# Attention that computes its scores once: probabilities turned by TensorE, sums taken from the turned copies, and another step order

## The chip, the cores and the metric

The kernel runs on all 8 cores of one Trainium2 chip. Each core computes two of the 16 sequences and exchanges nothing with the others. The metric is the device time of one execution in microseconds, taken from the slowest core.

## The reference, cut to what matters

```
x: 16 sequences of 256 tokens x 128 channels, fp32; 16 heads of 8 channels
L0 attention:  q, k = (semantic 4 channels, geometric 4 channels with rotary), a null key and null value per head
               scores = qs.ks / sqrt(4) + qg.kg / sqrt(4); causal mask, -1e9 above the diagonal; softmax; @ v; @ wo
L1 attention:  q, k, v = x @ qkv + bias; scores = q.k / sqrt(8) + bias(head, distance), causal; softmax; @ v; @ proj
ffn0, ffn1:    8 experts, top 2 by a gate, hidden 256 (ffn0: square of relu, no biases) or 512 (ffn1, with biases)
order (macaron): x += half of ffn0, attention 0, half of ffn0, half of ffn1, attention 1, half of ffn1
```

The softmax divides each head's exp(score - row's largest score) by the sum over the row.

## The kernel before

A core works on two **streams**, s0 and s1, each one sequence of 256 rows in two tiles of 128. Each stream passes six stages: ffn0, attn0, ffn0, ffn1, attn1, ffn1. All arithmetic of weight is in fp32 accuracy: the FFNs split every operand in a high and a low part (x_hi, x_lo, h_hi, h_lo, up_hi, up_lo and so on) and add three products of 128x256 for each (L227 to L229 up, L251 to L257 down), 1152 such matmuls in a launch. h_lo is computed by one of three routes: on POOL (ACT writes h by L338, POOL subtracts by L356), on DVE from ACT's h (L394), or on DVE alone (L397). `LO_EVERY = (2, 4)` sets how often DVE takes it in ffn0 and ffn1.

The **order** is written out. For each engine there are generators, one for each stream and one or two for the preparation of weights, tables and constants. A string of digits in `TURNS` says which generator issues its next step. The queue of an engine is strictly in order: a step that waits holds up what stands behind it on that engine, of the other stream too. So an attention of one stream interleaves with FFN work of the other where the strings have it so.

The **attention** of a stream, with four PSUM banks of its own:

- k and q are staged (k_stage, q_stage), turned by eight 128x128 matmuls against a unit matrix (L528) and copied to kT and qT, 32 partitions for a head, of which 24 rows carry the three parts of the fp32 accuracy.
- First scores, rows of queries on partitions: L538 and L539 per head, 24 rows by 128 or 256 keys, one bank of four per head. DVE adds the mask or the bias table and takes the row's largest value (L726, `tensor_tensor_reduce`, its full output thrown away as `junk`); one small carrier copy (L723) ahead of it for two heads.
- DVE places the maxima as two more rows in q_stage, TensorE turns q_stage again (L548), ACT copies (L630) to q2T.
- Second scores, keys on partitions, maxima already subtracted by the two more rows: L566 and L567, 26 rows. In attn1 DVE adds the bias table_k (L790, L791). ACT takes exp of both tiles of keys in one instruction of 384 columns (L646) into probs. In attn0 POOL zeroes the masked triangle (`affine_select`).
- Values: probs times v and a column of ones (L510, four heads at a time, 32x256 and 32x128), which gives the sums too. Copy to oT (L597), turned back (L578), division, projection (L583, L588).

A "head" below is one head of one stream; one attention stage of both streams has 32 of them. The names of the trace leave out stream numbers: `s_banks` is the PSUM of either stream.

Of the kernel before, what the change touches and what calls it, by code (L numbers as in the profile page):

```python
# [70 lines left out]
class Link:  # L71
# [5 lines left out]
    def __call__(self, instruction):  # L77
# [1097 lines left out]
```

## Time and profile before

| | |
|---|---|
| time, median of 3 runs | 333.35 us (330.57 to 333.71) |
| the profiled execution | 332.49 us; its slowest core, 6, spans 330.7 us |
| spans of the 8 cores | 325.0 to 330.7 us |
| busy on core 6 | PE 271.7, DVE 243.0, ACT 194.4, POOL 134.2 us |
| mean granted TensorE clock, 8 cores | 0.842 to 0.867 |

The trace is of core 6. Engines are PE (TensorE; PEld its weight loads), DVE, ACT, POOL and SP. A busy share says how much an engine did and not that it was waited for; times of start are microseconds from the start of the span. The median of the runs lies 0.9 us above the profiled execution.

### The profile page before, as it was taken

The page shows a single profiled execution, that of the slowest core. Times are in us where ns is not written, and L with a number is a line of the kernel's source. Part 1 is how long each engine was busy: PE and PEld are TensorE (multiplying, and loading weights), DVE is VectorE, ACT ScalarE, POOL GpSimd, SP SyncE. Part 2 cuts the span into 40 slices and gives each one's busy share as a digit, 9 for nine tenths or more (in the row PEclk, how much of TensorE's full clock was granted, in tenths as well). Part 3 has the DMA queues.
Part 4 walks back from the last instruction along what each step waited for, and adds up shares of the span by engine and source line. Part 5 has one row for each costly group of instructions (what it writes and reads, how often), then busy time and mean ns, then how long its engine had stood idle before and what let it go on. Part 6 is the DMA issues. An engine that isn't in the chain of part 4 may idle for free.

```text
span 330.7 us, 5990 instructions; the slowest of 8 cores (325.0 to 330.7 us)
## 1 busy us (share of the span) xinstructions
PE 271.7 (82%) x1992; PEld 227.4 (69%) x1992; DVE 243.0 (73%) x856; ACT 194.4 (59%) x387; POOL 134.2 (41%) x182
## 2 busy tenths in 40 slices
PE   2242499878698978978899979997979799999996
PEld 1132398746475646967899959985646568999995
DVE  4669988678980157568798876788776887698773
ACT  4417598844077424847778467741761266867872
POOL 1006956861067521304166556643000103563763
PEclk9999999996555595879999989999755559999999
DMA  7999800000000000000039998000000000000000
GB/s 152 228 242 307 179 10 1 2 2 0 0 3 2 0 0 2 1 2 1 0 59 122 119 126 89 1 3 1 2 0 1 2 0 1 2 2 1 19 1 18
DMA packets 15688, 14.07 MB, mean 43 GB/s; under 512 B 1504, under 2 KB 13608, under 8 KB 15656
## 3 DMA queue, kind: packets, MB, share of 16 engines
q1 hardware_dynamic: 15656, 13.68, 23.9%
q8 instruction: 16, 0.26, 0.4%
q14 instruction: 16, 0.13, 0.1%
HBM read 12.36 MB, written 1.31 MB: 41 GB/s over the span
## 4 chain that ended last, share of the span: by engine, by line
PE 64%; DVE 22%; ACT 4%; issue 4%; SPq 3%; DMA 2%; POOL 0%; DVEq 0%; POOLq 0%
PE s_banks L227 6%; PE s_banks L510 6%; PE s_banks L228 6%; PE s_banks L229 6%; PE s_banks L257 6%; PE s_banks L251 5%; PE s_banks L252 5%; PE s_banks L566 4%; DVE s_junk L726 4%; PE s_banks L517 2%; PE s_banks L237 2%; PE s_banks L538 2%; DVE s_wparts L442 2%; PE s_banks L578 2%; SPq L963 2%
## 5 line engine op out<-in xcount | busy, mean ns | idle before, releaser
L356 POOL TENSOR_TENSOR s_h_lo<-s_h,s_h_hi 128x512 fp32r<-128x512 f32 x56 | 73.2, 1312 | 85.8 <-ACT s_h L338 79.7
L333 ACT ACTIVATE s_h_hi<-s_scaled 128x512 fp32r<-128x512 f32 x96 | 60.4, 632 | 24.4 <-DVE s_scaled L384 18.0
L384 DVE SCALAR_TENSOR_TENSOR s_scaled<-s_banks,b,s_wb 128x256 f32<-128x256 f32 x128 | 55.0, 476 | 14.9 <-PE s_banks L229 11.8
L227 PE MATMUL s_banks<-s_x_hi,ffn_up_hi 128*128 128x256 f32 x192 | 62.4, 325 | 3.0 <-DVE s_scaled L379 1.2
L228 PE MATMUL s_banks<-s_x_lo,ffn_up_hi 128*128 128x256 f32 x192 | 56.8, 296 | 0.0
L229 PE MATMUL s_banks<-s_x_hi,ffn_up_lo 128*128 128x256 f32 x192 | 56.7, 295 | 0.0
L251 PE MATMUL s_banks<-s_h_hi,ffn_down_hi 128*128 128x256 f32 x192 | 51.4, 289 | 0.0
L252 PE MATMUL s_banks<-s_h_hi,ffn_down_lo 128*128 128x256 f32 x192 | 50.1, 283 | 0.0
L338 ACT ACTIVATE s_h<-s_scaled 128x512 f32<-128x512 f32 x76 | 47.1, 620 | 0.0
L227 PEld LDWEIGHTS s_banks<-s_x_hi,ffn_up_hi 128*128 128x128 f32 x192 | 39.8, 207 | 5.1 <-DVE s_scaled L379 1.5
L257 PE MATMUL s_banks<-s_h_lo,ffn_down_hi 128*128 128x256 f32 x192 | 39.9, 289 | 0.8 <-DVE s_h_lo L394 0.5
L228 PEld LDWEIGHTS s_banks<-s_x_lo,ffn_up_hi 128*128 128x128 f32 x192 | 39.5, 206 | 0.4 <-issue 0.3
L229 PEld LDWEIGHTS s_banks<-s_x_hi,ffn_up_lo 128*128 128x128 f32 x192 | 39.4, 205 | 0.0
L251 PEld LDWEIGHTS s_banks<-s_h_hi,ffn_down_hi 128*128 128x128 f32 x192 | 36.7, 191 | 0.2
L252 PEld LDWEIGHTS s_banks<-s_h_hi,ffn_down_lo 128*128 128x128 f32 x192 | 36.7, 191 | 0.0
L257 PEld LDWEIGHTS s_banks<-s_h_lo,ffn_down_hi 128*128 128x128 f32 x192 | 29.7, 191 | 2.5 <-DVE s_h_lo L394 1.1
L159 POOL TENSOR_TENSOR s_vare<-s_mv,first 128x2 f32<-128x2 f32 x12 | 2.5, 208 | 59.9 <-DVE s_mv L140 59.9
L379 DVE SCALAR_TENSOR_TENSOR s_scaled<-s_banks,s_wb 128x512 f32<-128x512 f32 x32 | 21.2, 684 | 7.5 <-PE s_banks L229 4.7
L538 PE MATMUL s_banks<-s_kT,s_qT 24*128 24x128 f32 x64 | 17.2, 401 | 7.6 <-DVE s_top L726 7.5
L726 DVE CUSTOM_DVE_ANT_0 s_junk<-s_banks,mask,s_null_s 128x128 bf16<-128x128 f32 x64 | 22.9, 411 | 0.0
L566 PE MATMUL s_banks<-s_q2T,s_kT 26*128 26x256 f32 x64 | 20.4, 544 | 2.5 <-ACT s_oT L597 1.2
L304 ACT COPY s_wb<-s_banks 128x512 f32<-128x512 f32 x32 | 18.5, 582 | 6.5 <-PE s_banks L237 6.3
(159 smaller groups left out, 542.6 us busy)
## 6 DMA issues: line engine op xcount, KB each, us to landing
ffn_up_raw<-in_up SPq DMA_DIRECT2D x4, 512.0 KB, 11.1
ffn_down_raw<-in_down SPq DMA_DIRECT2D x4, 512.0 KB, 12.4
table_k<-curves_dram SPq DMA_DIRECT2D x16, 128.0 KB, 7.8
table_q<-curves_dram SPq DMA_DIRECT2D x16, 128.0 KB, 10.7
ffn_up_raw<-in_up SPq DMA_DIRECT2D x4, 256.0 KB, 6.7
ffn_down_raw<-in_down SPq DMA_DIRECT2D x4, 256.0 KB, 7.9
curves_dram<-s_curves SPq DMA_DIRECT2D x4, 256.0 KB, 13.0
wqkv<-in_wqkv SPq DMA_DIRECT2D x2, 192.0 KB, 3.9
```

Source lines behind the costliest of these rows:

```text
L227: mm(u, f.up_hi[:, k, :], m.x_hi[:, :], start=True, stop=False)
L228: mm(u, f.up_hi[:, k, :], m.x_lo[:, :], start=False, stop=False)
L229: last = mm(u, f.up_lo[:, k, :], m.x_hi[:, :], start=False, stop=True)
L251: mm(y, f.down_hi[:, k, :], h, start=k == 0, stop=False)
L252: mm(y, f.down_lo[:, k, :], h, start=False, stop=False)
L257: q = mm(y, f.down_hi[:, k, :], h, start=False, stop=last and i == 1 and f.b2 is None)
L333: nc.scalar.activation(m.h_hi[:, j % NH, :], m.scaled[:, j % NS, :], rounded).then_inc(s.hi_full, 1)
L338: nc.scalar.activation(m.h[:, j % NH, :], m.scaled[:, j % NS, :], rounded).then_inc(s.h_full, 1)
L356: nc.gpsimd.tensor_tensor(m.h_lo[:, j % NH, :], m.h[:, j % NH, :], m.h_hi[:, j % NH, :].bitcast(fp32), ALU.subtract).then_inc(s.lo_pool, 1)
L384: i = v.scalar_tensor_tensor(out=m.scaled[:, j % NS, k * T:(k + 1) * T], in0=s.ps[:, j % NU, k * T:(k + 1) * T], scalar=f.b1[:, 2 * j + k: ...
L566: mm(o[:, 0:T], w.kT[rows, j, 0:P], w.q2T[rows, j, 0:T], start=True, stop=True)
L726: i = v.tensor_tensor_reduce(out=w.junk[:, h % NJ, lo:hi], in0=s.ps[:, h % 4, lo:hi], in1=f.bias_q(h, t), scale=1.0, scalar=least, op0=ALU ...
```

## The change

Each head's scores are computed once, queries on partitions, with the sign turned (the factor on q and the bias curves are negated). DVE adds mask or table and takes the row's **lowest** value, and its full output is now kept: it goes to `probs` in SBUF, in fp32. ACT takes exp in place, one instruction for each tile of queries, with the lowest value as bias per row and scale -1. TensorE then turns the three 128x128 blocks of a head into one PSUM bank of the stream (bank 1 for heads 0 to 11, then bank 0), a copy of 128x384 brings them to `pT`, on DVE for the odd heads and on ACT for the even ones, and the values read pT. Scores alternate between banks 2 and 3. The maxima's rows, their turning, q2T, the second scores, table_k and its addition, and POOL's triangles are gone; so are half of the bias curves and 16 of the 32 loads of tables. `LO_EVERY` becomes (2, 2), by which DVE computes h_lo itself in 9 of the 16 steps of an ffn1 stage and not in 5. All four strings of TURNS are new.

```
-LO_EVERY = (2, 4)
+LO_EVERY = (2,2)
+NSC, NPT = 4, 8
+TURN_HEADS_BANK_0 = 12
+EVAC_DVE = (1,3,5,7)
 TURNS = { "vector": (
-        "003303333303312323331122100301003030100000001110001111101011100111000101000110000010000111010111011111111111"
+        "003303330333333333021100332012120110101010110100001101001110001011001100011000101000111000111000111001000111"
...
+def copied_by_dve(h):
+    return h % 8 in EVAC_DVE
+def wait_turned(eng, s, b, h):
+    for sem, dve in ((s.pT_act, False), (s.pT_dve, True)):
+        total = sum(copied_by_dve(x) == dve for x in range(H))
+        up_to = sum(copied_by_dve(x) == dve for x in range(h + 1))
+        if up_to:
+            eng.wait_ge(sem, total * b + up_to)
+def copy_turned(eng, copy, s, b, h):
+    eng.wait_ge(s.pT_psum, H * b + h + 1)
+    if h >= NPT:
+        eng.wait_ge(s.pv_done, SETS * b + (h - NPT) // HPS + 1)
+    copy(w.pT[:, h % NPT, :], s.ps[:, turned_bank(h), 0:HC]).then_inc(s.pT_dve if copied_by_dve(h) else s.pT_act, 1)
...
 def attn_pe(...):
+    def scores(h):
+        if h >= 2:
+            pe.wait_ge(s.s1_read, H * b + h - 1)
+        rows, o = slice(SLOT * r, SLOT * r + KQ), s.ps[:, 2 + h % 2, :]
+        mm(o[:, 0:P], w.qT[rows, j, 0:P], w.kT[rows, j, 0:P], start=True, stop=True)
+        mm(o[:, P:HC], w.qT[rows, j, P:T], w.kT[rows, j, 0:T], start=True, stop=True).then_inc(s.s1_full, 1)
+    def turn(h):
+        pe.wait_ge(s.p_ready, H * b + h + 1)
+        if h == TURN_HEADS_BANK_0:
+            pe.wait_ge(s.o_copied, 2 * b + 1)
+        elif h:
+            wait_turned(pe, s, b, h - 1)
+        for at in range(0, HC, P):
+            i = tr(s.ps[:, turned_bank(h), at:at + P], w.probs[:, h % NSC, at:at + P], g.ident[:, :])
+        i.then_inc(s.pT_psum, 1)
     for h in range(H):
+        if h + 2 < H:
+            yield
+            scores(h + 2)
+        yield
+        turn(h)
+        if h % HPS == 0 and h:
             yield
             values(h // HPS - 1)
-    (maxima turned, L548; second scores, L566 and L567)
...
 attn_act:
+    for h in range(H + 1):
+        if h < H:
+            yield
+            act.wait_ge(s.s1_read, H * b + h + 1)
+            for t, (lo, hi) in enumerate(((0, P), (P, HC))):
+                p = w.probs[:, h % NSC, lo:hi]
+                i = nc.scalar.activation(p, p, ACT.Exp, bias=w.top[:, t, h:h + 1], scale=-1.0)
+            i.then_inc(s.p_ready, 1)
+        if h and not copied_by_dve(h - 1):
+            yield
+            copy_turned(act, nc.scalar.copy, s, b, h - 1)
...
 attn_dve:
-    def maxima(h):
-        if h % 2 == 0:
-            dve.wait_ge(s.s1_full, H * b + h + 2)
-            v.tensor_copy(w.dve_carrier[:, h % 4:h % 4 + 1], g.eps[:, 0:1])
+    def lowest(h):
+        dve.wait_ge(s.s1_full, H * b + h + 1)
+        if h >= NSC:
+            dve.wait_ge(s.pT_psum, H * b + h - NSC + 1)
+        v.tensor_copy(w.dve_carrier[:, h % 4:h % 4 + 1], g.eps[:, 0:1])
         for t, (lo, hi) in enumerate(((0, P), (P, HC))):
-            i = v.tensor_tensor_reduce(out=w.junk[:, h % NJ, lo:hi], in0=s.ps[:, h % 4, lo:hi], in1=f.bias_q(h, t), scale=1.0,
-                                       scalar=least, op0=ALU.add, op1=ALU.max, accum_out=w.top[:, t, h:h + 1])
+            i = v.tensor_tensor_reduce(out=w.probs[:, h % NSC, lo:hi], in0=s.ps[:, 2 + h % 2, lo:hi], in1=f.bias_q(h, t), scale=1.0,
+                                       scalar=most, op0=ALU.add, op1=ALU.min, accum_out=w.top[:, t, h:h + 1])
         i.then_inc(s.s1_read, 1)
+        lowest(h)
+        if h >= 2 and copied_by_dve(h - 2):
+            yield
+            copy_turned(dve, v.tensor_copy, s, b, h - 2)
-        v.tensor_tensor(out[:, 0:T], s2[:, 0:T], f.bias_k(h, T), ALU.add)
-        v.tensor_tensor(out[:, T:HC], s2[:, T:HC], f.bias_k(h, P), ALU.add)
```

The new order shows in three places. On DVE in the first FFN, before: s1_wparts belongs to the gate of stream 1 (its small steps end here), s0_scaled is the first weighing of stream 0's hidden activations, and L978, L976 are low parts of weights.

```order
L445 TENSOR_TENSOR s1_w<-s1_w,s1_wparts 128x16
L442 CAST s1_wparts<-s1_w 128x6x8
L379 SCALAR_TENSOR_TENSOR s0_scaled<-s0_banks,s0_wb 128x512 x2
L978 TENSOR_TENSOR ffn0_up_lo<-ffn0_up_raw,ffn0_up_hi 128x256
L394 TENSOR_TENSOR s0_h_lo<-s0_h,s0_h_hi 128x512
L379 SCALAR_TENSOR_TENSOR s1_scaled<-s1_banks,s1_wb 128x512
L379 SCALAR_TENSOR_TENSOR s0_scaled<-s0_banks,s0_wb 128x512 x2
L976 TENSOR_TENSOR ffn0_down_lo<-ffn0_down_raw,ffn0_down_hi 128x256
```

And now, the rows from stream 0's first weighing on; L1000 to L1005 prepare the bias curves.

```order
L374 SCALAR_TENSOR_TENSOR s0_scaled<-s0_banks,s0_wb 128x512
L1000 TENSOR_REDUCE s1_distance<-s1_rel 128x16
L131 BN_STATS s1_bn<-s1_x 128x6 x2
L135 BN_AGGR s1_mv<-s1_bn 128x2 x2
L142 TENSOR_SCALAR s1_xn<-s1_x,s1_mv 128x128 x2
L374 SCALAR_TENSOR_TENSOR s0_scaled<-s0_banks,s0_wb 128x512
L389 TENSOR_TENSOR s0_h_lo<-s0_h,s0_h_hi 128x512
L945 TENSOR_TENSOR ffn0_down_lo<-ffn0_down_raw,ffn0_down_hi 128x256
L947 TENSOR_TENSOR ffn0_down_lo<-ffn0_down_raw,ffn0_down_hi 128x256
L1004 TENSOR_SCALAR s1_curves<-s1_banks 16x129
L1005 TENSOR_SCALAR s1_curves<-s1_banks 16x127
```

The weighing of stream 0, which stood behind stream 1's gate, now stands ahead of stream 1's normalisation and gate.

On ACT in the first FFN, before: s0_wb and s1_wb are the gate's weights spread over partitions, s1_wT is stream 1's gate turned, and the casts make the high parts of ffn1's weights.

```order
L304 COPY s0_wb<-s0_banks 128x512
L969 CAST ffn1_up_hi<-ffn1_up_raw 128x1024
L969 CAST ffn1_down_hi<-ffn1_down_raw 128x1024
L969 CAST ffn1_up_hi<-ffn1_up_raw 128x1024
L969 CAST ffn1_down_hi<-ffn1_down_raw 128x1024
L969 CAST ffn1_up_hi<-ffn1_up_raw 128x1024
L969 CAST ffn1_down_hi<-ffn1_down_raw 128x1024
L321 COPY s1_wT<-s1_banks 72x256
L333 ACTIVATE s0_h_hi<-s0_scaled 128x512
L338 ACTIVATE s0_h<-s0_scaled 128x512
```

And now:

```order
L309 ACTIVATE s1_gexp<-s1_banks,s1_rstd 128x8 x2
L316 COPY s1_wT<-s1_banks 72x256
L299 COPY s0_wb<-s0_banks 128x512
L938 CAST ffn1_up_hi<-ffn1_up_raw 128x1024
L299 COPY s1_wb<-s1_banks 128x512
L328 ACTIVATE s0_h_hi<-s0_scaled 128x512
L333 ACTIVATE s0_h<-s0_scaled 128x512
L938 CAST ffn1_down_hi<-ffn1_down_raw 128x1024
L938 CAST ffn1_up_hi<-ffn1_up_raw 128x1024
```

The six casts for ffn1 that stood ahead of the copy of stream 1's gate (L321) now stand behind it (L316) and alternate with ffn0's activations.

On PE in attn0, before, well into the second scores:

```order
L566 MATMUL s1_banks<-s1_q2T,s1_kT 128x256
L567 MATMUL s1_banks<-s1_q2T,s1_kT 128x128
L510 MATMUL s0_banks<-s0_probs,s0_v 32x256 x4
L510 MATMUL s0_banks<-s0_probs,s0_v 32x128 x4
L566 MATMUL s1_banks<-s1_q2T,s1_kT 128x256
L567 MATMUL s1_banks<-s1_q2T,s1_kT 128x128
```

And now, at the steady part of the heads:

```order
L525 MATMUL s1_banks<-s1_kT,s1_qT 128x128
L526 MATMUL s1_banks<-s1_kT,s1_qT 128x256
L535 MATMUL s0_banks<-first,s0_probs 128x128 x3
L535 MATMUL s1_banks<-first,s1_probs 128x128 x3
L545 MATMUL s0_banks<-s0_pT,s0_v 32x256 x4
L545 MATMUL s0_banks<-s0_pT,s0_v 32x128 x4
L525 MATMUL s0_banks<-s0_kT,s0_qT 128x128
L526 MATMUL s0_banks<-s0_kT,s0_qT 128x256
```

Scores of 128 and 256 keys, three turned blocks and, for every fourth head, the values now follow each other head by head and stream by stream; no second scores stand between them.

## Rows read from the trace of the kernel before

**Rows 1.** The page: busy time of the engines, and granted clock in 40 slices.
```profile
PE 271.7 (82%) x1992; PEld 227.4 (69%) x1992; DVE 243.0 (73%) x856; ACT 194.4 (59%) x387; POOL 134.2 (41%) x182
...
PEclk9999999996555595879999989999755559999999
```

**Rows 2.** PE from 66.1 to 69.5 us, and the two attentions: `start, duration, what`, first starts.
```profile
66.47 0.87 PE L528 MATMUL s_banks<-ident_r,s_k_stage 128*128 128x128 f32 x8
...
69.15 0.34 PE L538 MATMUL s_banks<-s_kT,s_qT 24*128 24x128 f32 x3
```

**Rows 3.** Busy time of each engine (and instructions) in six stretches, then granted clock.
```profile
66.10:69.50 3.40, 2.51 (x26) 2.12 (x26) 2.00 (x9) 2.51 (x6) 2.40 (x6) 1.00 0.00 0
76.40:117.30 40.90, 36.44 (x262) 24.98 (x262) 21.57 (x128) 19.57 (x45) 16.71 (x51) 0.50 0.00 1
236.80:274.30 37.50, 33.05 (x210) 22.65 (x209) 28.19 (x145) 17.60 (x38) 1.56 (x3) 0.50 0.01 1
287.00:310.00 23.00, 22.77 (x196) 22.34 (x195) 19.15 (x58) 16.55 (x33) 13.82 (x13) 1.00 0.02 7
69.15:123.33 54.18, 44.75 (x320) 30.32 (x321) 31.53 (x176) 24.48 (x58) 22.66 (x64) 0.62 0.00 1
210.90:285.90 75.00, 67.52 (x487) 50.61 (x487) 59.93 (x283) 38.62 (x81) 14.89 (x20) 0.73 0.01 1
```

**Rows 4.** Timeline of DVE in the first 45 us (start, duration, operation).
```profile
13.75 0.19 DVE L442 CAST s_wparts<-s_w 128x48 bf16<-128x48 f32 x1
...
31.28 1.20 DVE L442 CAST s_wparts<-s_w 128x48 bf16<-128x48 f32 x1
...
37.29 1.27 DVE L379 SCALAR_TENSOR_TENSOR s_scaled<-s_banks,s_wb 128x512 f32<-128x512 f32 x2
```

**Rows 5.** Timeline of POOL and of PE in the first 45 us.
```profile
27.40 1.27 POOL L976 TENSOR_TENSOR ffn_up_lo<-ffn_up_raw,ffn_up_hi 128x512 fp32r<-128x512 f32 x1 [10.02 <-ACT ffn_up_hi L969]
...
37.43 0.43 PE L274 MATMUL s_banks<-ident_bf,s_wparts 128*72 128x128 bf16 x2 [10.50 <-DVE s_wparts L442]
```

**Rows 6.** Groups of instructions by line and shape: busy us, mean ns of one, idle before.
```profile
L566 PE MATMUL s_banks<-s_q2T,s_kT 26*128 26x256 f32 x64 | 20.4, 544 | 2.5 <-ACT s_oT L597 1.2 <-DVE s_biased_scores L791 0.9
...
L790 DVE TENSOR_TENSOR s_biased_scores<-s_banks,table_k 128x256 f32<-128x256 f32 x32 | 13.3, 417 | 5.2 <-PE s_banks L567 5.1
...
L791 DVE TENSOR_TENSOR s_biased_scores<-s_banks,table_k 128x128 f32<-128x128 f32 x32 | 8.9, 279 | 0.0
...
L646 ACT ACTIVATE s_probs<-s_banks 128x384 f32<-128x384 f32 x32 | 14.2, 496 | 8.1 <-PE s_banks L567 8.0
...
L397 DVE SCALAR_TENSOR_TENSOR s_h_lo<-s_scaled,s_h_hi 128x512 fp32r<-128x512 f32 x20 | 15.1, 757 | 2.6 <-ACT s_h_hi L333 2.4
```

**Rows 7.** Timeline of PE: transposes of 128x128 (L578) and products with the values (L510).
```profile
112.79 1.97 PE L578 MATMUL s_banks<-first,s_oT 128*128 128x128 f32 x8
...
115.31 1.51 PE L510 MATMUL s_banks<-s_probs,s_v 128*32 128x256 f32 x16
...
120.11 1.10 PE L578 MATMUL s_banks<-first,s_oT 128*128 128x128 f32 x8 [0.71 <-ACT s_oT L597]
```

**Rows 8.** Timeline of DVE: maxima of the first attention.
```profile
69.88 0.35 DVE L726 CUSTOM_DVE_ANT_0 s_junk<-s_banks,mask,s_null_s 128x128 bf16<-128x128 f32 x1
...
84.21 0.15 DVE L723 COPY s_dve_carrier<-first 128x1 f32<-128x1 f32 x1
...
85.62 0.15 DVE L723 COPY s_dve_carrier<-first 128x1 f32<-128x1 f32 x1
...
97.93 0.48 DVE L726 CUSTOM_DVE_ANT_0 s_junk<-s_banks,mask,s_null_s 128x256 bf16<-128x256 f32 x1
```

**Rows 9.** Timeline of PE: where the stretches of the sum end.
```profile
123.33 0.39 PE L227 MATMUL s_banks<-s_x_hi,ffn_up_hi 128*128 128x256 f32 x1 [0.83 <-DVE s_x_lo L404]
...
210.90 0.34 PE L538 MATMUL s_banks<-s_kT,s_qT 24*128 24x128 f32 x4
...
284.97 1.04 PE L578 MATMUL s_banks<-first,s_oT 128*128 128x128 f32 x8
```

More of the change, by code:

```diff
@@ L626, in attn_act @@
         nc.scalar.copy(to, s.ps[:, bank, :].rearrange("p (j t) -> p j t", t=T)).then_inc(s.kq_copied, 1)
-    for half in range(2):
-        yield
-        act.wait_ge(s.max_psum, 2 * b + half + 1)
-        nc.scalar.copy(w.q2T[:, 2 * half:2 * half + 2, :], s.ps[:, half, :].rearrange("p (j t) -> p j t", t=T)).then_inc(s.q2_ready, 1)
-    for h in range(H):
-        yield
-        pair = h // 2
-        if h == BANK.index(0):
-            copy_sums(0)
-            yield
-        if f.null:
-            act.wait_ge(s.s2_full, h + 1)
-            src = s.ps[:, BANK[h], 0:HC]
-        else:
-            act.wait_ge(s.s2_biased, h + 1)
-            src = w.biased[:, h % NB, :]
-        if h % 2 == 0 and pair >= NPR:
-            act.wait_ge(s.pv_done, SETS * b + (pair - NPR) // 2 + 1)
-        nc.scalar.activation(w.probs[:, pair % NPR, h % 2, :], src, ACT.Exp).then_inc(s.p_raw, 1)
-        if h == 1 and f.null:
-            yield
-            act.wait_ge(s.null_in, 1)
-            nc.scalar.activation(w.null_p[:, :], w.null_d[:, :], ACT.Exp).then_inc(s.null_exp, 1)
+    for h in range(H + 1):
[9 more added lines that the diff above has]
+            copy_turned(act, nc.scalar.copy, s, b, h - 1)
+        if h == HPS * 2 + 2:
+            yield
+            copy_sums(0)
+    if f.null:
+        yield
+        act.wait_ge(s.null_in, 1)
+        nc.scalar.activation(w.null_p[:, :], w.null_d[:, :], ACT.Exp).then_inc(s.null_exp, 1)
     yield
@@ L659, in attn_pool @@
     w, v = s.attn, nc.gpsimd
-    def keep(pair):
-        pool.wait_ge(s.p_raw, 2 * pair + 2)
-        v.tensor_tensor(w.carrier[:, pair:pair + 1], g.eps[:, 0:1], g.eps[:, 0:1], ALU.mult)
-        for at in (0, T):
-            d = w.probs[:, pair % NPR, :, at:at + P]
-            i = v.affine_select(out=d, in_=d, pattern=[[0, 2], [1, P]], compare_op=ALU.is_ge, fill=0.0, base=0, channel_multiplier=-1)
-        i.then_inc(s.p_ready, 1)
     yield from norm_pool(nc, pool, s, g, n)
@@ L703, in attn_pool @@
     if f.null:
[L704 to L714 removed]
+        yield
@@ L781, in attn_dve @@
         dve.wait_ge(s.s1_read, H)
-        v.tensor_tensor(w.null_d[:, :], w.null_s[:, :], w.top[:, :, :].rearrange("p t h -> p (t h)"), ALU.subtract).then_inc(s.null_in, 1)
-    else:
-        for h in range(H):
-            yield
-            dve.wait_ge(s.s2_full, H * b + h + 1)
-            if h >= NB:
-                dve.wait_ge(s.p_raw, H * b + h - NB + 1)
-            s2, out = s.ps[:, BANK[h], :], w.biased[:, h % NB, :]
-            v.tensor_tensor(out[:, 0:T], s2[:, 0:T], f.bias_k(h, T), ALU.add)
-            v.tensor_tensor(out[:, T:HC], s2[:, T:HC], f.bias_k(h, P), ALU.add).then_inc(s.s2_biased, 1)
+        v.tensor_tensor(w.null_d[:, :], w.top[:, :, :].rearrange("p t h -> p (t h)"), w.null_s[:, :], ALU.subtract).then_inc(s.null_in, 1)
     yield
```

207 lines of the change are left out of this document (73 added, 134 removed).

## The prediction

> **What bounds the kernel now.** I read the page's busy times and granted clock first [rows 1], then the busy time of each engine in stretches [rows 3], then the timelines where the two attentions begin and end. TensorE is busy 271.7 of 330.7 us, DVE 243.0: neither explains the time by itself, and the stretches differ. In pure FFN work PE is the bound: from 287 to 310 us it is busy 22.77 of 23.00 us at full clock, 196 instructions, 0.117 us each [rows 3]. The first attention runs from 69.15 us [rows 2] to the first FFN matmul behind it at 123.33 us [rows 9]: 54.2 us, in which DVE is busy 31.5 us and PE 44.8 [rows 3], with the clock granted at 0.50 for 40.9 us of it, the level of 1.2 GHz. PE's busy time there is stretched work: 262 short instructions in 36.4 us. The second attention, 210.90 us to the last turning of its outputs at 284.97, which ends at about 285.9 [rows 9], takes 75.0 us with 152 FFN matmuls inside; DVE is busy 59.9 us of them, PE 67.5, again with 37.5 us at clock 0.50 [rows 3]. Third, the first FFN holds a hole of 10.50 us at 37.43, ended by DVE's s_wparts [rows 5].
>
> So I sum by stretch: start, attention 0, the FFN between, attention 1, the tail.
>
> **Start: -6 us.** DVE's order puts stream 1's gate chain ahead of stream 0's first weighing. The chain's small steps take 1.20 us at 31.28 us, where the same step took 0.19 at 13.75 [rows 4]; POOL began its splits of weights at 27.40 [rows 5], so I take the stretching for the two engines getting in each other's way. The weighing of stream 0 starts only at 37.29 [rows 4], and PE waits with it. The new order puts it ahead of the chain and ACT's casts for ffn1, on which POOL's splits depend, behind stream 1's gate copy. The most that can come of this is the whole hole, 10.5 us. What stands against it: the casts and the splits now fall into ffn0, where ACT and POOL already feed PE, and the moved stream 1 projection (some 1.4 us of PE) stands ahead of the first scores. The bounds are 0 and -10; I take -6, first scores at 63 us.
>
> **Attention 0: -9.7 us.** Per head, DVE's maxima cost 0.705 us now: two heads lie 1.41 us apart from carrier to carrier [rows 8]. The kept output in fp32 and the minimum change no size that the trace shows; I cost that at nothing, and 0.1 us per head at the worst. One more carrier for two heads (0.15 us, partly overlapped): +0.05. Half of the copies, 128x384 from PSUM: not in the trace; L790 and L791 give 0.279 for 128 columns and 0.417 for 256 [rows 6], so 0.555 for 384, or about 0.50 from start to start, +0.25 per head. Sum 1.0 us per head, 32 us for 32 heads, and 3 us of staging and division: 35. DVE never reaches that: over the 32 heads of the first scores, 69.88 to 98.41, it did 0.89 us per head for 0.705 of work, 79% [rows 8]. 35 / 0.79 = 44.5 us against 54.2. The other engines lie under this. ACT: exp took 0.496 for 384 columns in one instruction [rows 6]; two instructions cost between 0.50 and 0.99, I take 0.65, plus half a copy 0.25: 0.9 per head. PE: eight 128x128 turnings take 1.10 us at full clock and 1.97 at half, so three add 0.32 or 0.69 us; values for four heads take 1.51 at half [rows 7], 0.38 per head; scores, from the slots of the old second ones (L566 0.544 alone, overlapped by half) [rows 6], about 0.3: 0.7 per head at full clock, 1.4 at half. POOL's triangles go; POOL wasn't the bound there.
>
> **The FFN between: +5.1 us.** In the new order of PE the first scores of attention 1 stand behind 726 FFN matmuls and not 682: 44 by 0.117 us [rows 3]. That is work taken out of attention 1.
>
> **Attention 1: -18 us.** 78 FFN matmuls lie within it and not 152. DVE's busy time of 59.9 us [rows 3] loses the additions, 13.3 + 8.9 = 22.2 [rows 6], and some 6 FFN steps of 1.2 us; it gains 16 copies (8.9), 16 carriers (2.4) and a little low-part work (1.2): 42.8 us. At the share it held before, 59.9 / 75.0 = 80% [rows 3], that is 53.5 us. Counted per head as above (32 + 9 of FFN + 6 others, at 80%) it is 58.5. I take 57 against 75.0.
>
> **Tail: +3.5 us.** 348 FFN matmuls follow attention 1 and not 318: 30 by 0.117. Here DVE's part is larger than before: LO_EVERY moves 16 low parts of 0.757 us [rows 6] to DVE, 12.1 us over both ffn1 stages. DVE is busy 19.15 of 23 us there [rows 3]; an ffn1 step of 12 matmuls lasts 1.40 us, and a quarter more of its steps with 0.757 adds 0.19 us to 1.17: 1.36. It fits, by 0.04 us. That is the thinnest cover in the sum: if it fails by 0.1 us a step, the 32 ffn1 steps cost 3 us.
>
> **Sum:** -6 - 9.7 + 5.1 - 18 + 3.5 = -25.1 us. The profiled execution took 332.49 us for a span of 330.7, so 307.4; the median of the runs lies 0.9 us higher: **308 us**.
>
> **The clock.** The sum holds only if PE isn't slow in attention. From 66.1 to 69.5 us PE did almost nothing but 128x128 turnings (eight in 0.87 us [rows 2]) and its clock stayed at 1.00; from 76.4 to 117.3, with instructions of 24 and 26 rows, it was 0.50 [rows 3]. In the new order three turnings of 128x128 and the values fill each head, so I expect full clock for most of both attentions. For this sentence alone: the Trainium skill, "TensorE: Matmul & The Clock Gate", Part 4: PE-mode transpose, says that the full clock doesn't engage for transpose mode, since it doesn't count as PE-busy in the same way; of this chip's turnings the row of 66.1 to 69.5 shows only that they don't lower the clock in 3.4 us. By that rule the half-clock case below, 323 us, would be the forecast.
>
> **Rivals.**
>
> *Half clock stays.* The turnings don't hold the clock and PE needs 1.4 us per head, more than DVE's 1.0. Attention 0: 32 by 1.4 is 45, at 90% 50 us, +6. Attention 1: 45 us and 78 FFN matmuls by 0.234, 18 us, is 63, at 95% 66, +9. Time: 323. For it speaks that both attentions were at 0.50 for long; against it the row of turnings.
>
> *Given back outside.* The attentions gain, but the start doesn't (casts and splits of ffn1 meet ffn0), and DVE misses in ffn1 by 0.1 us a step: +6, +3: 317 to 318. For it: DVE's cover of 0.04 us; ACT's and POOL's moved work.
>
> *The chain of a head decides: slower.* Scores 0.34, lowest 0.35 + 0.48, exp 0.65, turning 0.5, copy 0.55: 2.9 us through four engines, each with a strict order, with two score banks and one bank of turned blocks in a stream. Copies stand behind `lowest` on DVE and behind the exps on ACT, and TensorE's turning of head h waits for the copy of h - 1, with the next scores and the other stream's work queued behind it. Two streams overlap it, so it should be hidden; if the streams fall in step, each head costs up to 2.0 us and not the 1.39 of my sum: 64 by 0.61, +39, 347 us. From +0.39 us per head (25.1 / 64) the change is slower than before. The first scores show the danger: 79% at four banks and no return path.
>
> *No change.* The gains in attention meet losses of the same size: around 332.
>
> **How the numbers follow.** Forecast 308: 0.50. Given back: 0.20. Half clock: 0.15. Chain, slower: 0.10. No change: 0.05. The forecast's own bounds are 296 (start -10, attention 1 at 53.5, and DVE at 85% in attention 0) and 315 (start 0). The range to hold 8 in 10 takes in the half-clock case: 296 to 325. Within 1% is about what a measurement of this kernel can't tell from no change. Faster by over 1% 0.83, within 1% 0.07, slower 0.10, the ends of the cases counted in.
>
> **What would show each step.** The hole at 37 us gone and first scores at 63 us; attention 0 in 43 to 46 us and attention 1 in 54 to 59; granted clock near 1 in both (0.5: the second case); in the last stretch DVE under 97% busy and PE still 0.117 us an instruction (over: the third); DVE in attention waiting for PE's turnings, and PE for the copies, for more than a fifth of the time: the chain. DVE's total should come to about 249 us, ACT's to 209, POOL's to 98. The prediction is wrong if DVE's return path costs more than half a copy per head, or if the two streams' orders don't interleave as their strings have them.

## The result, and the profile after

The changed kernel takes 350.19 us (median of 4 runs, 348.93 to 351.79) against 333.53 us for the kernel before: ratio 1.052, 95% interval 1.042 to 1.062. It is slower by 5%; forecast were 308 us. The profiled execution took 349.47 us, its slowest core, 6 again, spans 347.7. Here and below, executions in which the cores of one die take over 1% longer than those of the other, at a lower clock, or which lie over 1.5% above the kernel's quickest, count in the medians and not in the ratios.

The page gives the first answer, beside [rows 1]: TensorE is busy 31 us more, DVE, for which 249 us were forecast, 247, ACT 212 (forecast 209) and POOL 102 (98). The granted clock lies at 0.50 for longer: on core 6 some 65 us in attention 0 and 34 in attention 1, where it was 41 and 38 before [rows 3].

```profile
PE 303.2 (87%) x2022; PEld 249.0 (72%) x2022; DVE 246.9 (71%) x851; ACT 212.1 (61%) x459; POOL 102.2 (29%) x114
...
PEclk9996986965555556898978999997678955999999
```

The cores don't agree as they did before (325.0 to 330.7 us). Four of them take 8 to 13 us more than the others, at a clock lower by 0.04 to 0.06:

```profile
core 0: 347.1 us, clock 0.828
core 1: 335.6 us, clock 0.873
core 2: 335.9 us, clock 0.873
core 3: 345.3 us, clock 0.822
core 4: 337.6 us, clock 0.868
core 5: 347.4 us, clock 0.823
core 6: 347.7 us, clock 0.813
core 7: 334.4 us, clock 0.872
```

In another run of the same kernel it was cores 1 and 7 alone (346.7 and 347.1 us, clock 0.823), and core 6 took 336.8. The time is the slowest core's, and each of the four launches had at least two cores near 347 us or above.

The stretches of the sum end, on core 6, at these instructions of PE: the first scores of attention 0 at 69.44 (below), the first FFN matmul behind it, the first scores of attention 1, and the last turning of its outputs, which answer to [rows 2] and [rows 9].

```profile
135.73 0.56 PE L222 MATMUL s_banks<-s_x_hi,ffn_up_hi 128*128 128x256 f32 x1
...
228.87 0.32 PE L525 MATMUL s_banks<-s_kT,s_qT 24*128 24x128 f32 x1 [0.38 <-ACT s_qT L632]
...
298.60 1.04 PE L584 MATMUL s_banks<-first,s_oT 128*128 128x128 f32 x8
```

| stretch (core 6) | before | after | moved | forecast |
|---|---|---|---|---|
| start, to the first scores | 69.15 | 69.44 | +0.3 | -6 |
| attention 0 | 54.2 | 66.3 | +12.1 | -9.7 |
| FFN between | 87.6 | 93.1 | +5.5 | +5.1 |
| attention 1 | 75.0 | 70.8 | -4.2 | -18 |
| tail | 44.8 | 48.1 | +3.3 | +3.5 |

Two stretches came as forecast. On the other cores the FFN between took 85 to 88 us before and 93 to 96 now, the tail 44.7 and 48.0 everywhere. The miss is in the attentions and at the start.

**Attention.** The windows of core 6, columns as in [rows 3] (PE, its weight loads, DVE, ACT, POOL, clock): attention 0, attention 1, pure FFN, and the first FFN from 28 to 51 us.

```profile
69.44:135.73 66.29, 63.17 (x333) 41.89 (x333) 40.38 (x200) 38.21 (x101) 4.78 (x9) 0.52 0.00 1
228.87:299.64 70.77, 66.16 (x429) 47.16 (x430) 46.83 (x229) 44.46 (x112) 7.25 (x13) 0.76 0.00 1
303.00:330.00 27.00, 27.00 (x231) 26.53 (x230) 24.37 (x68) 17.25 (x33) 11.04 (x10) 1.00 0.02 6
28.00:51.00 23.00, 19.37 (x134) 18.36 (x134) 16.44 (x24) 22.73 (x37) 21.16 (x16) 0.85 0.30 97
```

In attention 0 PE is busy 63.2 of 66.3 us at clock 0.52. DVE, which the forecast took for the bound, is busy 40.4 us, 61%; the forecast gave it 35 us of work in 44.5 us.

The cores run the same instructions at different clocks, and that gives the clock's price with nothing in the program changed. On core 4 the clock was full through the whole of attention 1, which took 57.5 us there, where core 6 took 70.8 at 0.76; the forecast was 57:

```profile
232.14:289.60 57.46, 51.95 (x429) 38.04 (x430) 45.97 (x229) 44.01 (x112) 7.24 (x13) 1.00 0.01 1
```

Attention 0 had full clock on no core. It took 66.3 us on the five cores with a mean of 0.52 there, and 54.9 on the three with 0.72 (1, 2 and 7). Core 7 shows both levels in one attention, first 75 to 99 us, then 100 to 115:

```profile
75.00:99.00 24.00, 24.00 (x132) 15.69 (x130) 15.70 (x85) 16.27 (x42) 0.00 (x0) 0.50 0.00 1
100.00:115.00 15.00, 13.74 (x120) 9.28 (x119) 12.60 (x64) 12.71 (x34) 0.63 (x1) 1.00 0.01 2
```

At 0.50 PE is busy all 24.00 us; at 1.00 it is busy 92% of the time, DVE 84% and ACT 85%, and PE does 8.0 instructions per us and not 5.5. Core 7's clock rose at 100.0 us, core 6's only at 137.3. One head on PE at half clock (core 6; L535 is the turning, L525 and L526 the scores), from start to start 0.83, 0.27 and 0.45 us:

```profile
85.07 0.90 PE L535 MATMUL s_banks<-first,s_probs 128*128 128x128 f32 x3
85.90 0.47 PE L525 MATMUL s_banks<-s_kT,s_qT 24*128 24x128 f32 x1
86.17 0.52 PE L526 MATMUL s_banks<-s_kT,s_qT 24*128 24x256 f32 x1
86.62 1.54 PE L535 MATMUL s_banks<-first,s_probs 128*128 128x128 f32 x6
```

The same at full clock (core 7), 0.47, 0.17 and 0.26; the scores marked x2 are one head of each stream, started 0.007 us apart:

```profile
100.39 0.55 PE L535 MATMUL s_banks<-first,s_probs 128*128 128x128 f32 x3
100.86 0.33 PE L525 MATMUL s_banks<-s_kT,s_qT 24*128 24x128 f32 x2
101.03 0.34 PE L526 MATMUL s_banks<-s_kT,s_qT 24*128 24x256 f32 x2
101.29 0.55 PE L535 MATMUL s_banks<-first,s_probs 128*128 128x128 f32 x3
```

With the values (four heads from 93.14 to 94.58 us at half clock, 0.36 each):

```profile
93.14 1.51 PE L545 MATMUL s_banks<-s_pT,s_v 128*32 128x256 f32 x16
94.58 0.48 PE L525 MATMUL s_banks<-s_kT,s_qT 24*128 24x128 f32 x2
```

a head whose scores stand alone costs PE 1.9 us at half clock and 1.1 at full. Over the 28 heads that core 6 worked on at half clock in attention 0 the mean is 1.8, since a few scores of the two streams stood side by side; 32 heads at 1.8 are 57 of the 66.3 us. The forecast had put 1.4 and 0.7. What it missed are the changes of kind: three turnings and the change behind them take 0.83 us at half clock, where turnings in a row start 0.21 us apart, and the two score matmuls, 0.72 us, were put at 0.3.

**Start.** The hole of 10.50 us [rows 5] is gone, as forecast: DVE weighs stream 0 at 30.79 us and not 37.29, and by 45 us PE has begun 119 FFN matmuls where it had begun 52 before. Then the lead is lost: 172 against 127 by 55 us, 181 against 170 by 62. In PE's timeline, then in DVE's:

```profile
27.16 0.43 PE L269 MATMUL s_banks<-ident_bf,s_wparts 128*72 128x128 bf16 x2 [2.02 <-DVE s_wparts L437]
...
36.93 0.39 PE L222 MATMUL s_banks<-s_x_hi,ffn_up_hi 128*128 128x256 f32 x1 [1.58 <-DVE s_scaled L374]
...
44.90 0.62 PE L252 MATMUL s_banks<-s_h_lo,ffn_down_hi 128*128 128x256 f32 x2 [2.05 <-DVE s_h_lo L389]
...
67.96 1.56 PE L552 MATMUL s_banks<-wqkv,s_xT 128*128 128x384 f32 x4 [0.91 <-ACT s_xT L170]
...
69.44 0.33 PE L525 MATMUL s_banks<-s_kT,s_qT 24*128 24x128 f32 x2
```

```profile
29.67 1.19 DVE L1024 CAST b_split<-b_sum 72x128 bf16<-72x128 f32 x1
...
30.79 1.27 DVE L374 SCALAR_TENSOR_TENSOR s_scaled<-s_banks,s_wb 128x512 f32<-128x512 f32 x2
...
43.53 1.31 DVE L389 TENSOR_TENSOR s_h_lo<-s_h,s_h_hi 128x512 fp32r<-128x512 f32 x1 [5.47 <-ACT s_h L333]
```

DVE waits 5.47 us for ACT's h, and PE for DVE. ACT is busy 22.73 of 23 us from 28 to 51 (the last row of the windows above): the eight casts for ffn1 of about 1.05 us stand among the activations. Stream 1's projection (67.96) goes ahead of the first scores.

**What was sized right.** The copy of 128x384 takes 0.555 us on DVE, as worked out, 0.476 on ACT; the exps came a little dearer, 0.400 and 0.497 us (some 0.36 each from start to start) against 0.65 for the two.

```profile
L639 ACT ACTIVATE s_probs<-s_probs,s_top 128x128 f32<-128x128 f32 x64 | 25.6, 400 | 9.5 <-DVE s_top L713 9.5
...
L639 ACT ACTIVATE s_probs<-s_probs,s_top 128x256 f32<-128x256 f32 x64 | 31.8, 497 | 0.0
...
L512 ACT COPY s_pT<-s_banks 128x384 f32<-128x384 f32 x32 | 15.0, 476 | 23.5 <-PE s_banks L535 23.5
...
L512 DVE COPY s_pT<-s_banks 128x384 f32<-128x384 f32 x32 | 17.7, 555 | 9.0 <-PE s_banks L535 8.5
```

### The profile page after: what moved, and what is told of

The parts are those of the page before. It is cut to its first block, busy times and chain, and to the rows that moved or that the text cites. A ratio compares the mean times of both kernels' runs of the same rounds, so it can differ in the third digit from the quotient of the medians.

```text
span 347.7 us, 6118 instructions; the slowest of 8 cores (334.4 to 347.7 us)
## 1 busy us (share of the span) xinstructions
PE 303.2 (87%) x2022; PEld 249.0 (72%) x2022; DVE 246.9 (71%) x851; ACT 212.1 (61%) x459; POOL 102.2 (29%) x114
## 4 chain that ended last, share of the span: by engine, by line
PE 65%; DVE 18%; ACT 8%; issue 5%; DMA 2%; SPq 0%; DVEq 0%; ACTq 0%
PE s_banks L535 11%; PE s_banks L545 6%; PE s_banks L222 5%; PE s_banks L525 5%; PE s_banks L252 5%; PE s_banks L224 5%; PE s_banks L223 5%; PE s_banks L246 5%; PE s_banks L247 4%; PE s_banks L526 4%; DVE s_scaled L374 2%; PE s_banks L552 2%; DVE s_h_lo L389 2%; DMA ffn_up_raw<-in_up 2%; PE s_banks L232 2%
## 5 line engine op out<-in xcount | busy, mean ns | idle before, releaser
L351 POOL TENSOR_TENSOR s_h_lo<-s_h,s_h_hi 128x512 fp32r<-128x512 f32 x40 | 53.4, 1337 | 103.9 <-ACT s_h L333 96.2
L639 ACT ACTIVATE s_probs<-s_probs,s_top 128x128 f32<-128x128 f32 (+1 forms) x128 | 49.5, 449 | 9.5 <-DVE s_top L713 9.5
L535 PE MATMUL s_banks<-first,s_probs 128*128 128x128 f32 x192 | 47.9, 386 | 4.6 <-DVE s_pT L512 2.4
L222 PEld LDWEIGHTS s_banks<-s_x_hi,ffn_up_hi 128*128 128x128 f32 x192 | 41.1, 214 | 5.8 <-DVE s_scaled L374 3.0
L535 PEld LDWEIGHTS s_banks<-first,s_probs 128*128 128x128 f32 x192 | 29.7, 192 | 15.7 <-issue 11.2
L223 PEld LDWEIGHTS s_banks<-s_x_lo,ffn_up_hi 128*128 128x128 f32 x192 | 40.9, 213 | 0.1
L333 ACT ACTIVATE s_h<-s_scaled 128x512 f32<-128x512 f32 x60 | 37.0, 620 | 0.0
L710 DVE COPY s_dve_carrier<-first 128x1 f32<-128x1 f32 x64 | 9.6, 150 | 34.4 <-PE s_banks L526 34.2
L512 ACT COPY s_pT<-s_banks 128x384 f32<-128x384 f32 x32 | 15.0, 476 | 23.5 <-PE s_banks L535 23.5
L392 DVE SCALAR_TENSOR_TENSOR s_h_lo<-s_scaled,s_h_hi 128x512 fp32r<-128x512 f32 x36 | 27.6, 771 | 2.0 <-ACT s_h_hi L328 2.0
```

The source lines that it names most:

```text
L222: mm(u, f.up_hi[:, k, :], m.x_hi[:, :], start=True, stop=False)
L223: mm(u, f.up_hi[:, k, :], m.x_lo[:, :], start=False, stop=False)
L333: nc.scalar.activation(m.h[:, j % NH, :], m.scaled[:, j % NS, :], rounded).then_inc(s.h_full, 1)
L351: nc.gpsimd.tensor_tensor(m.h_lo[:, j % NH, :], m.h[:, j % NH, :], m.h_hi[:, j % NH, :].bitcast(fp32), ALU.subtract).then_inc(s.lo_pool, 1)
L535: i = tr(s.ps[:, turned_bank(h), at:at + P], w.probs[:, h % NSC, at:at + P], g.ident[:, :])
L639: i = nc.scalar.activation(p, p, ACT.Exp, bias=w.top[:, t, h:h + 1], scale=-1.0)
```

## The experiments

Ratios are against the kernel before, measured beside each (333.5 to 334.3 us median); "changed kernel" is the one above, 350.2 us.

**e1: scores that read 128 partitions.**

```
-        rows, o = slice(SLOT * r, SLOT * r + KQ), s.ps[:, 2 + h % 2, :]
+        rows, o = slice(0, P), s.ps[:, 2 + h % 2, :]
```

> The changed kernel, but both score matmuls of a head read all 128 partitions of qT and kT and not the head's 24 rows: each head's scores are then the sum over its set of four heads (this part of the computation is changed). Same instructions, columns, order and waits. Theory 1 (TensorE is the bound in attention because its clock is granted at 0.50 there, and the clock fell because most of its work is 24-row scores with gaps): the granted clock stays at 1.00 through most of both attentions, attention 0 takes about 55 us and not 72 on the profiled core, all eight cores come under 336 us, time 325 to 335 us. Theory 2 (the chain of a head through four engines and its in-order queues sets the time): the clock may rise, but the time stays within 1% of 350 us. Theory 3 (DVE with its return copies is the bound): 345 to 350 us.

317.0 us (316.8 to 318.0), ratio 0.949 (0.946 to 0.953): 33 us less than the changed kernel, with the same instructions. Each head's scores are here the sum over four heads, so this is a measuring device and no kernel to use. All eight cores lie between 308.7 and 315.0 us, at clock 0.946 to 0.960; the page's clock is that of core 3, the slowest:

```profile
PEclk9999998696899995987989999999999999999999
```

Its stretches on core 6 end here:

```profile
113.44 0.37 PE L222 MATMUL s_banks<-s_x_hi,ffn_up_hi 128*128 128x256 f32 x1
...
207.01 0.33 PE L525 MATMUL s_banks<-s_kT,s_qT 128*128 128x128 f32 x1 [0.39 <-ACT s_qT L632]
...
262.04 1.04 PE L584 MATMUL s_banks<-first,s_oT 128*128 128x128 f32 x8
```

Attention 0 takes 44.2 us (69.2 to 113.44; forecast 44.5), attention 1 56.1 (forecast 57). The windows, 80 to 105 us and attention 1, show who is the bound then:

```profile
80.00:105.00 25.00, 21.88 (x220) 16.48 (x212) 23.76 (x133) 23.32 (x65) 0.63 (x1) 1.00 0.01 2
207.00:263.10 56.10, 47.32 (x429) 37.72 (x430) 45.63 (x229) 43.74 (x112) 7.28 (x13) 1.00 0.00 1
```

In the first DVE is busy 95%, ACT 93%, PE 88%; in attention 1 it is 81, 78 and 84%. So theory 1 holds, though the time came 8 us under its range, and the forecast's working of the attentions was the working of a full clock. One thing besides the clock moved: a head's steps on PE now start 0.24 to 0.39, 0.14 to 0.17 and 0.17 to 0.18 us apart, where core 7 of the changed kernel had 0.47, 0.17 and 0.26. Attention 1 tells the two apart: from core 6 to core 4 of the changed kernel the clock alone is worth 13.3 us, and from there to e1 the cheaper changes are worth 1.4 more.

```profile
91.14 0.55 PE L535 MATMUL s_banks<-first,s_probs 128*128 128x128 f32 x3
91.45 0.30 PE L525 MATMUL s_banks<-s_kT,s_qT 128*128 128x128 f32 x1
91.59 0.34 PE L526 MATMUL s_banks<-s_kT,s_qT 128*128 128x256 f32 x1
91.77 0.49 PE L535 MATMUL s_banks<-first,s_probs 128*128 128x128 f32 x3
92.16 0.33 PE L525 MATMUL s_banks<-s_kT,s_qT 128*128 128x128 f32 x1
92.33 0.34 PE L526 MATMUL s_banks<-s_kT,s_qT 128*128 128x256 f32 x1
92.50 0.22 PE L525 MATMUL s_banks<-s_kT,s_qT 128*128 128x128 f32 x1
```

**e2: each turning twice.**

```
-        for at in range(0, HC, P):
+        for at in list(range(0, HC, P)) * 2:
```

> The changed kernel with each of the three 128x128 turnings of a head issued twice into the same place. Adds 192 turnings, 0.213 us each from start to start at half clock, 0.109 at full. Theory 1 (TensorE is the bound at half clock): if the clock stays as it is, 20 us more in each attention, 385 to 390 us; if the added dense work brings the clock up, the 21 us that it costs at full clock are about what the clock gives back, 335 to 355 us, with the granted clock near 1.00 in attention. Theory 2 (chain): each turning adds to the chain of a head only in part: 355 to 370 us at an unchanged clock. Theory 3 (DVE is the bound): no change, 350 us.

340.6 us (340.0 to 341.3): 192 more turnings, 21 us of PE at full clock, and 10 us *less* time. The score matmuls are untouched here, so e1's cheaper changes of kind play no part: with more work the clock came up, to 1.00 for all of attention 1 on every core (slices 27 to 35 on core 5, below), and lay at 0.50 for 7 to 21 us of attention 0. Attention 1 takes 65.6 us at full clock: 8.1 more than on core 4 of the changed kernel, for 96 turnings, and 5.2 less than on its core 6.

```profile
PEclk9999989695589999797978999999999999999999
```

The forecast weighed a rule of the Trainium skill, "TensorE: Matmul & The Clock Gate", Part 4, by which transposes don't count toward the full clock as other work does. The trace doesn't agree with it here: with nothing but transposes added the granted clock rose. The trace names these transposes MATMUL like the rest, so it doesn't show by itself that they run in the mode that the page means.

**e3: 0.5 us more of DVE for every second head.**

```
+    if copied_by_dve(h):
+        copy.__self__.tensor_reduce(w.extra[:, h // 2 % 4:h // 2 % 4 + 1], s.ps[:, turned_bank(h), 0:HC], AX.X, ALU.add)
     copy(w.pT[:, h % NPT, :], s.ps[:, turned_bank(h), 0:HC])
```

> The changed kernel with one more DVE instruction ahead of each of DVE's 32 return copies: it sums the turned bank of 128x384 to one unused column, some 0.5 us of DVE. Adds 16 us of DVE work over the two attentions. Theory 3 (DVE is the bound): 12 to 16 us more, 362 to 366 us. Theory 2 (chain): the copy comes 0.5 us later for every second head: 6 to 16 us more. Theory 1 (TensorE is the bound, DVE busy 62 to 69% in attention): under 4 us more, 350 to 354 us, most of it where a core is at full clock.

361.7 us (356.5 to 363.4), 11.5 more than the changed kernel. That is beyond what theory 1 allowed, and within the range of the chain's theory, 6 to 16 us more. In attention 0 core 6 passed the last scores 1.9 us *earlier* than in the changed kernel (125.3 against 127.2), since its clock was full from 101 to 107.8 us; in attention 1 they took 66.2 us and not 62.0. In attention 1 the clock was at 0.50 for 41 us on six of the eight cores, on core 6 of the changed kernel for 34. The run doesn't separate load, chain and clock; e14 does it better.

**e4: ACT's ffn1 casts and POOL's splits in attention 0.** The strings of ACT and POOL alone change: the eight digits of casts stand from ACT's 73rd step on, every third one, and POOL's sixteen digits of splits stand together from its 21st step on.

> The changed kernel with ACT's eight casts of ffn1's weights moved from the first ffn0 into attention 0, and POOL's sixteen splits behind them, to where POOL is idle there. Theory A (the lead of 12 us that the new order wins by FFN matmul 48 is lost because ACT, busy without a pause from 28 to 51 us, feeds TensorE late): first scores at 62 to 64 us and not at 69.4; in attention 0 the casts add ACT work that is hidden while TensorE is the bound; time 342 to 346 us. Theory B (the lead is lost elsewhere: DVE's low parts, stream 1's projection ahead of the first scores): first scores at 68 us or later, time 348 to 352 us.

343.0 us (339.7 to 344.4), ratio 1.020 (1.013 to 1.027). First scores at 61.5 to 64.3 us on the eight cores: theory A. The lead had been lost to ACT and POOL, whose work moved together, and moving it gives 7 us back. Core 7 had full clock through attention 1 here, and took 57.5 us for it, as core 4 of the changed kernel.

**e5: two heads' scores together.**

```
+            pe.wait_ge(s.s1_read, H * b + h)
...
+        for part in range(2):
+            for x in (h, h + 1):
+                j, r = divmod(x, HPS)
+                rows, o = slice(SLOT * r, SLOT * r + KQ), s.ps[:, 2 + x % 2, :]
+                if part == 0: mm(o[:, 0:P], ...)
+                else: mm(o[:, P:HC], ...).then_inc(s.s1_full, 1)
```

> The changed kernel with the scores of two heads issued together: first the 128-key matmuls of heads h and h+1, then their 256-key matmuls, at the place where head h's stood; the wait is that both score banks have been read. The two heads lie in different groups of 32 partitions, and matmuls on such groups started 0.007 us apart where they stood side by side, against 0.27 and 0.45 us alone at half clock. Theory 1 (TensorE's time per head at half clock is the bound): the scores cost 0.36 us less per head at half clock, 23 us over 64 heads if the clock stays at half, and less of TensorE's time is 24-row work, so the clock should be full for longer: 325 to 338 us. Rival (the score banks' double buffering is what hides DVE): TensorE waits for both banks to be read before each pair, DVE for the pair's scores: no gain, 345 to 355 us.

329.7 us (327.3 to 331.7, 10 runs), ratio 0.989 (0.985 to 0.994): faster than both kernels, at the edge of what can be told. The second of two scores starts 0.003 us behind the first. The clock is higher too: 0.50 for 10 to 24 us in attention 0 and for 17 us, on core 4 (the slowest, below) for 34, in attention 1.

```profile
PEclk9995979995569987977979999999955658999999
```

**e6: e5 with e4's casts.**

> e5 and e4 together. If their gains are separate (attention; start), the time is e5's less 7 us: 318 to 331 us. If both work through the clock, less than the sum: within 3 us of the better of the two.

329.4 us, ratio 0.990 (0.985 to 0.996): nothing on top of e5. First scores are at 61.6 to 64.4 us, but attention 0 takes 51 to 56 us (45 to 49 in e5): the clock is at 0.50 for 24 to 34 us of it, and ACT, with the casts, is busy 44.5 us and not 37. Which of the two takes the lead away isn't shown by this run; see e13.

**e7: the kernel before, scores that read 128 partitions** (both kinds, as in e1).

> The kernel before, with all four score matmuls of a head (first and second scores) reading 128 partitions and not 24 or 26: each head's scores are then the sum over its set of four heads (this part of the computation is changed), nothing else moves. It tells what the clock costs the kernel before. Theory 1: before was bound in attention by DVE and TensorE together, at half clock for 41 and 38 us; at full clock it gains 8 to 20 us, 313 to 325 us, and the changed kernel of e1 at 317.0 us is then little or nothing faster: the change's own gain would be small even at full clock. Rival (before is bound by DVE in attention and the clock costs it nothing): 331 to 335 us, and the change would be worth 17 us at full clock.

323.4 us (320.0 to 323.6), ratio 0.969 (0.962 to 0.975), 10 us less. Its clock is better but not full: 0.50 still for 17 to 27 us of attention 0. The 128 rows (clock and cheaper changes together) are worth 10 us to the kernel before and 33 to the changed one. Between e7 and e1 lie 6 us in favour of the change, not 25. Attention 0 takes 49 to 53 us in e7 and 44.3 in e1, attention 1 65 to 69 and 56.1, so the change wins 15 to 20 us there and not 28. The FFN between and the tail cost it some 12, and the start's 6 us are missing. The clock of e7 isn't full, so even this comparison favours the change.

**e8: LO_EVERY back at (2, 4).**

> The changed kernel with LO_EVERY back at (2, 4): POOL and ACT take 16 of the low parts of ffn1 back from DVE, at the same places of their strings. If DVE's 12 us more bind in ffn1 (cover of 0.04 us a step): 345 to 348 us. If they don't: 350 to 352 us, or more where ACT is late with h.

353.0 us (348.2 to 354.8, 6 runs): not faster, but the clock spreads its cores over 327 to 346 us, so the time says little. The tail does, at full clock in both: 50.4 us on every core, against 48.0 in the changed kernel, where PE is busy 27.00 of 27.00 us (above). So DVE's 12 us more in ffn1 cost nothing, as the forecast had it, and even save 2.4 us. Six of the cores had full clock through attention 1, and took 57.5 us for it.

**e9 and e10: dense matmuls that nobody reads**, one and two per head (e10 has `range(2)`), ahead of each pair of scores.

```
+        for x in (h, h + 1):
+            for _ in range(1):
+                mm(s.ps[:, 2 + x % 2, HC:512], g.ident_r[:, :], w.kT[:, 0, 0:P], start=True, stop=True)
```

> e5 (two heads' scores together) with one more matmul of 128 rows by 128 columns per head, whose result nobody reads, ahead of each pair of scores; 64 in all, about 0.06 us each at full clock, 0.11 at half. If what lowers the clock is that TensorE's work in attention is too thin (e1), the dense matmuls shorten the stretches at 0.50 (in e5 72 to 82 and 232 to 249 us on core 6) and the time falls by 0 to 6 us: 324 to 330 us. If the clock doesn't follow, the time rises by their price: 333 to 337 us.

> e6 (pairs and late casts, 329.4 us) with two such dense matmuls per head, 128 in all, 7 us at full clock. In e6 the lead of the late casts was lost to longer stretches at 0.50 in attention 0 (67 to 100 us and not 72 to 82). If dense work keeps the clock up there: 318 to 328 us. If not: 336 to 343 us.

e9: 336.6 us (331.0 to 339.5, 10 runs), ratio 0.998 (0.991 to 1.005): no gain over e5, the case in which the clock doesn't follow. e10: 347.5 us (341.0 to 350.0), worse than either case had it; its quickest execution is 10 us behind e6's slowest. More dense work isn't enough by itself. What else decides stays open.

**e11 and e12: 128 partitions with each head's own scores.** The other heads' rows of qT are multiplied by 0 on ACT and DVE; e12 has the late casts too.

```
+    def alone(h):
+        nc.scalar.mul(w.q_alone[:, h % 4, :], w.qT[:, h // HPS, :].bitcast(fp32), g.own_rows[:, h % HPS:h % HPS + 1]).then_inc(s.qm_act, 1)
...
-        mm(o[:, 0:P], w.qT[rows, j, 0:P], w.kT[rows, j, 0:P], start=True, stop=True)
+        mm(o[:, 0:P], q[:, 0:P], w.kT[:, j, 0:P], start=True, stop=True)
```

> The changed kernel with scores that read all 128 partitions and are nevertheless each head's own: ahead of a head's scores qT's set of four heads is multiplied by a column that is 1 on the head's 32 partitions and 0 elsewhere (even heads on ACT, about 0.37 us, odd heads on DVE, 0.2 to 0.4 us, both into k_stage's space). It is e1 with the reference's result. The clock should be as in e1 (0.50 for 4 to 7 us in attention 0, none in attention 1); DVE's 0.1 to 0.2 and ACT's 0.19 us more per head cost part of what e1 gained: 319 to 328 us, faster than before. Rival (the two masks stand in the chain ahead of the scores and TensorE waits for them): 330 to 345 us.

> e11 with e4's late casts. With the clock at full in attention, the lead of the late casts (4 to 7 us by e4) should survive: e11 less 4 to 7 us. Rival (ACT, now with casts, masks, exps and copies in attention 0, becomes the bound there): e11 within 2 us.

e11: 333.1 us, ratio 0.998 (0.993 to 1.003); e12: 330.1, 0.992 (0.988 to 0.995). e11 lies in the range of the rival, e12 gains 3 us where 4 to 7 were expected. 16 of e1's 33 us are lost again: the masks add 12 us to DVE and 13 to ACT, and the clock is at 0.90 to 0.94 on average and not at 0.95 to 0.96. Which of the two costs what wasn't taken apart.

**e13: e1 with the late casts.**

> e1 (scores read 128 partitions; each head's scores are the sum over its set of four heads) with e4's late casts. Whether the start's gain is real once the clock no longer answers to everything: e4 gained 7 us at a changing clock, e6 nothing on top of e5. If the 5 to 6 us of lead at the first scores are kept to the end: 311 to 313 us. If attention 0 gives them back because ACT is its bound there (busy 91% in e1): 315 to 318 us.

317.1 us (316.2 to 318.8), e1 again: the lead of some 6 us at the first scores is gone by the first FFN matmuls behind attention 0 (stream 1's projection at 118 to 121 us, in e1 at 118 to 122). Attention 0 takes 50.7 us and not 44.3, with ACT busy 44 to 45 of them and the clock at 0.85 to 0.90. The start's term was worth nothing here even where it was won.

**e14: e1 with e3's load.**

> e1 with e3's extra DVE instruction of some 0.5 us ahead of each of DVE's 32 return copies (scores are again sums over four heads). The forecast took DVE for the bound in attention once the clock is full. If so, 12 to 16 us more: 329 to 333 us. If TensorE or the chain of a head is the bound even then: under 5 us more, 317 to 322 us.

334.7 us (333.8 to 337.7, 10 runs), ratio 1.005 (1.002 to 1.008): 17.7 us more than e1 for 16 us of added DVE work. The mean clock is lower too, 0.89 to 0.93; but on core 4, at 0.97 in attention 1, that attention takes 62.6 us, 6.5 more than in e1, for 6.4 more of DVE. From 80 to 105 us on core 0, at clock 0.97:

```profile
80.00:105.00 25.00, 18.25 (x172) 13.67 (x175) 24.70 (x125) 19.57 (x52) 0.00 (x0) 0.97 0.01 2
```

DVE is 99% busy, PE 73%. With the clock near full, and with e1's cheaper changes on PE, DVE is the bound there. In the changed kernel at full clock PE is still busier (52.0 of 57.5 us on core 4) than DVE (46.0).

**e15: e5 with the casts at the end of attention 0.**

> e5 (pairs of scores) with ACT's ffn1 casts still later than in e6: not in the first part of attention 0, where they lengthened the stretch at 0.50 in e6, but from its last heads on, and POOL's splits behind. If the lead at the start then survives: 321 to 326 us, faster than both kernels. If the ffn1 splits come too late for ffn1 or the clock falls elsewhere: 328 to 335 us.

340.6 us (339.7 to 341.2), 11 us worse than e5. A miss. First scores lie 6 us earlier and attention 0 takes 45 to 47 us, no more than in e5, but the FFN between takes 112 to 114 us and not 95 to 96, where POOL's splits now stand among ffn0's low parts, and attention 1 about 68 and not 62 on six of the cores, at a clock of 0.75 or less.

## Why the prediction was wrong

- **The clock** is the step that failed: "I expect full clock for most of both attentions". It rested on one row, 66.1 to 69.5 us [rows 3], in which turnings stood next to each other. In the new order 24-row scores and their changes stand between the turnings. On core 6 the clock went to 0.50 at 72.4 us and stayed for 65 us, and in attention 1 it was there for 34. What that costs is shown three times: by core 4 against core 6 in one execution of the same program (57.5 and 70.8 us), by e1 and by e2. Why the clock falls on one core and not on another is not shown; core 4 held it with the same mix of instructions.
- **The half-clock rival**, given 0.15, was the case that came, and it was mis-sized: 323 us where 350 were measured. Three terms make the difference on core 6: the start's missing 6.4 us, 16.3 in attention 0 (66.3 us and not 50) and 4.8 in attention 1 (70.8 and not 66). It had 1.4 us of PE per head where 1.8 were measured, 1.9 with the scores alone. Its scores were priced as 0.3 of "overlapped by half" from L566, whose matmuls of two streams had stood side by side; alone the scores take 0.72. At full clock its own terms (0.32, 0.19 and 0.3) make 0.8 and not 0.7; 1.1 were measured.
- **DVE as the bound**: at full clock the times came, 44.2 and 56.1 us for 44.5 and 57 in e1, and 57.5 in attention 1 of the changed kernel itself. In attention 0 two errors cancel, which is luck: DVE did 38 us of work in e1 and not 35, at a share of 86% and not 79. In attention 1 it did 46 and not 42.8. e14 shows DVE at 99%, but only with e1's cheaper scores.
- **The start**: the hole went, its 6 us did not come. The bound of 0 held. The prediction named the cause (casts and splits meet ffn0); e4 shows it, e13 that even the won lead isn't kept.
- **The moved FFN matmuls** (+5.1 and +3.5) came as +5.5 and +3.3, and the thin cover of DVE in ffn1 held (e8).
- **The chain of a head**, the rival that ended on the slower side with 347 us, came close to the measured 350 by luck. e1 leaves every one of its waits in place and takes 33 us away.
- **The range** ended at 325 us because its upper end was taken from the mis-sized rival.

## What to carry to other kernels

Where PE's clock is granted at two levels, price an attention or any stretch of thin matmuls at both, from start to start and with the changes of kind, and give the low level the larger chance unless the trace shows *that mix* of instructions at the high one, on all cores: the time is that of the slowest. Here the clock was worth 13 us in one attention, and a head on PE cost 1.9 us at the low level and 1.1 at the high one. Matmuls on different partition groups are worth trying side by side: in e5 that shortened the thin work, and the clock was higher as well. A price taken from matmuls that overlap doesn't hold for the same matmuls alone.

## What the runs showed of the hardware

- The same program on eight cores of one chip settled at different clocks: in attention 0 core 7's rose at 100.0 us, core 6's at 137.3, their spans 13 us apart, and core 4 alone was full through attention 1. Which cores these are changes from run to run.
- Adding 192 turnings made a kernel 10 us faster (e2), adding 128 dense matmuls made another at least 10 us slower (e10).
- At full clock a 256-column score matmul of 24 rows held up the next turning for 0.26 us, one of 128 rows for 0.17 to 0.18; from the first of three turnings to the scores behind them it was 0.47 us with 24 rows and 0.24 to 0.39 with 128 (core 7 of the changed kernel and core 6 of e1).
